# Denominators by one spread product and a wide reciprocal, and an earlier register load

### Which function is being tuned?

```python
# mix: 8 heads of 32, N = 3125; qn, kn normalized, v1 = [1, v], vN = v1 / N
kv_mod = einsum('bhni,bhnj,bhne->bhije', kn, kn, vN)
kv = einsum('bhnd,bhne->bhde', kn, vN)
vsum = jnp.sum(vN, axis=-2)[:, :, None, :]
y = A * einsum('bhni,bhnj,bhije->bhne', qn, qn, kv_mod) \
    + scale**2 * Bc * einsum('bhnd,bhde->bhne', qn, kv) + scale**4 * Cc * vsum
y_norm, y = y[..., :1], y[..., 1:]
y = y / y_norm                       # the denominators of the change
out = transpose(y).reshape(B, N, H * D) @ Wproj.T + bproj
# attention over edges
msg = alpha[:, :, None] * h[src]
out = segment_sum(msg, dst, num_segments=N)
```

### What was edited?

Denominators. Before, TensorE makes them compact at c = 2 (four products 128x4 per column group, L1491); VectorE adds N, inverts 128x16 values and copies them out to 128x512; at c = 3 TensorE transposes these four tiles into bank 5 (L1500), and ScalarE copies them to SBUF. After, one product with the block matrix at c = 2 gives every denominator, already repeated over its 32 rows; ScalarE copies it to SBUF at c = 2 and adds N as a bias; at c = 3 VectorE inverts all 128x512 values in place, before it adds the mixed output of that step. The waits of TensorE for bank 5 follow.

Register. In the feature steps VectorE loads the tile number of the first accumulation ahead of the sums of squares; before, it loaded it behind them.

```diff
+        nodes = sb("nodes", [P, 1])            # filled with float(N)
@@ ScalarE, squares_of_sums
-                if c == 3:
-                    act.wait_ge(s_rb, r + 1)
+                if c == 2:
+                    act.wait_ge(s_dn, r + 1)
                     if r >= 2:
                         act.wait_ge(s_yT, r - 1)
-                    A_.copy(rbc[r % 2][:, 0:w], ps[:, 5, 0:w]).then_inc(s_rbc, 1)
+                    A_.activation(rbc[r % 2][:, 0:w], ps[:, 5, 0:w], ACT.Identity, bias=nodes[:, 0:1]).then_inc(s_rbc, 1)
@@ TensorE
             def denominators(r):
                 w = width(r // KD)
                 pe.wait_ge(s_z16s, r + 1)
-                for j in range(w // P):
-                    last = MM(ps[:, 5, j * QC:(j + 1) * QC], tq[r % 2][:, j * P:(j + 1) * P], blocks[:, 0:P:MD],
-                              start=True, stop=True)
-                last.then_inc(s_dn, 1)
-
-            def spread(r):
-                w = width(r // KD)
-                pe.wait_ge(s_den, r + 1)
-                pe.wait_ge(s_mor, mixed(r, 1))
-                for j in range(w // P):
-                    last = TR(ps[:, 5, j * P:(j + 1) * P], tq[r % 2][:, j * P:(j + 1) * P], identf[:, :])
-                last.then_inc(s_rb, 1)
+                MM(ps[:, 5, 0:w], blocks[:, :], tq[r % 2][:, 0:w], start=True, stop=True).then_inc(s_dn, 1)
...
-                    (gram_products, half_shifts, denominators, spread)[c](r)
+                    if c < 3:
+                        (gram_products, half_shifts, denominators)[c](r)
                 edge_sums(edges(S_A + n))
                 if n < ZR and c >= 2 and r >= KD:
-                    if c == 2:
-                        pe.wait_ge(s_den, r + 1)
-                    else:
-                        pe.wait_ge(s_rbc, r + 1)
+                    pe.wait_ge(s_rbc, r + 1)
+                    pe.wait_ge(s_mor, mixed(r, c - 2))
                     mix_out(mixed(r, c - 2))
@@ VectorE, feature steps
-            def accumulate(b, s):
-                t = dve.value_load(ts_row[0:1, b * SB + s:b * SB + s + 1], min_val=0, max_val=NT - 1)
+            def tile_of(b, s):
+                return dve.value_load(ts_row[0:1, b * SB + s:b * SB + s + 1], min_val=0, max_val=NT - 1)
+
+            def accumulate(b, s, t=None):
+                if t is None:
+                    t = tile_of(b, s)
...
+                first = edges(step)[0:1]
+                tile = tile_of(first[0] - 2, 0) if first and first[0] >= 2 else None
                 if 0 <= t - 1 < NT:
                     summed = squares_a(t - 1)
                     squares_b(t - 1, summed)
-                edge_batches(edges(step)[0:1])
+                edge_batches(first, tile)
@@ VectorE, mixing steps
             def inverses(r):
-                n = width(r // KD) // P * QC
-                dve.wait_ge(s_dn, r + 1)
-                st(V.tensor_scalar(rt[:, 0:n], ps[:, 5, 0:n], float(N), None, ALU.add))
-                st(V.reciprocal(rt[:, 0:n], rt[:, 0:n]))
-                V.tensor_copy(tq[r % 2][:, 0:n * MD].rearrange("p (n c) -> p n c", c=MD), over(rt[:, 0:n], MD)).then_inc(s_den, 1)
+                w = width(r // KD)
+                dve.wait_ge(s_rbc, r + 1)
+                st(V.reciprocal(rbc[r % 2][:, 0:w], rbc[r % 2][:, 0:w]))
...
-                if c == 2:
+                if c == 3:
                     inverses(r)
                 if n < ZR and c >= 2 and r >= KD:
                     add_mixed(mixed(r, c - 2))
```

More of the change, by code:

```diff
@@ L550, in gps_layer @@
         s_dn = sem("denominators_summed")
-        s_den = sem("denominators_read")
         s_ksq = sem("key_squares")
@@ L561, in gps_layer @@
         s_sided = sem("side_products_read")
-        s_rb = sem("inverses_spread")
-        s_rbc = sem("inverses_in_sbuf")
+        s_rbc = sem("denominators_in_sbuf")
         o = 0
@@ L1641, in _ @@
             V.memset(cnt, 0.0)
+            V.memset(nodes[:, :], float(N))
             V.memset(offs, 0.0)
@@ L1900, in accumulate, with edge_batches @@
                 V.tensor_tensor(q, q, ps[:, 6 + s, 0:ACOL], ALU.add).then_inc(s_accd, 1)
-            def edge_batches(batches):
+            def edge_batches(batches, t=None):
                 for b in batches:
@@ L1906, in edge_batches @@
                     if b >= 2:
-                        accumulate(b - 2, 0)
+                        accumulate(b - 2, 0, t)
                     if b >= OB:
@@ L2078, in gram_terms @@
                 if r >= 2:
-                    dve.wait_ge(s_rb, r - 1)
+                    dve.wait_ge(s_dn, r - 1)
                 V.scalar_tensor_tensor(tq[r % 2][:, 0:w], ps[:, 5, 0:w], sk[g][:, 0:1], qT[:, g, b * BW:b * BW + w],
@@ L2086, in quotients @@
                 dve.wait_ge(s_y, r + 1)
-                dve.wait_ge(s_rbc, r + 1)
                 V.scalar_tensor_tensor(yT[b % 2][:, g, 0:w], ps[:, 4, 0:w], sv[g][:, 0:1], rbc[r % 2][:, 0:w],
```

### What does the profiler show before the change?

The page is one execution under the profiler, slowest core; times in us unless marked ns, Lnnn a source line. Parts: engine busy times, 40 slices in busy tenths (PEclk is TensorE's granted clock), DMA queues, the critical chain, the costliest instruction groups (busy, mean ns, idle before and its releaser), DMA issues.

```text
span 1354.7 us, 25698 instructions
## 1 busy us (share of the span) xinstructions
PE 1169.9 (86%) x7992; PEld 851.8 (63%) x7993; DVE 797.6 (59%) x1680; ACT 713.7 (53%) x2419; POOL 741.8 (55%) x690
## 2 busy tenths in 40 slices
PE   5989756778888879999999995557999999999996
PEld 4655433345555555555545564457999999999995
DVE  7789779789999855445454457975323322322321
ACT  2700011599999999777777774331333333333331
POOL 5577302877777777777777775702333333333322
PEclk9989867989999879999999998558999999999998
DMA  6654664333333333333333335951212112212211
GB/s 206 224 163 151 215 217 157 92 107 102 103 103 100 99 101 101 117 102 117 115 116 101 114 113 181 388 201 32 35 35 40 31 34 37 33 33 35 34 22 13
DMA packets 69857, 146.34 MB, mean 108 GB/s; under 512 B 16040, under 2 KB 44028, under 8 KB 68604
## 3 DMA queue, kind: packets, MB, share of 16 engines
q0 software_dynamic: 34688, 74.47, 21.5%
q1 hardware_dynamic: 33292, 67.96, 14.3%
q10 hardware_dynamic: 1776, 2.65, 0.6%
HBM read 125.55 MB, written 20.41 MB: 108 GB/s over the span
## 4 chain that ended last, share of the span: by engine, by line
PE 56%; DVE 22%; ACT 6%; issue 6%; POOL 5%; DMA 2%; DVEq 2%; SPq 1%; POOLq 0%; ACTq 0%
PE ps L1608 15%; PE ps L1618 14%; PE ps L1308 6%; POOL arena L874 5%; ACT arena L1010 5%; DVE arena L1891 4%; PE ps L1246 4%; PE ps L1511 3%; PE ps L1523 3%; PE ps L1215 2%; DVE acc L1900 1%; DVEq L1895 1%; PE ps L1255 1%; DVE arena L1848 1%; PE ps L1469 1%
## 5 line engine op out<-in xcount | busy, mean ns | idle before, releaser
L874 POOL DMA_INDIRECT arena<-h_d,tables x440 | 455.0, 1034 | 135.2 <-issue 129.8
L1010 ACT ACTIVATE arena<-arena 128x64 f32<-128x64 f32 x1280 | 317.5, 337 | 3.2 <-DMA arena<-h_d,tables 3.2
L1308 PE MATMUL ps<-arena 128*128 128x264 f32 x880 | 226.1, 402 | 20.8 <-DVE acc L1900 11.3
L916 POOL DMA_INDIRECT out<-acc,tables x56 | 89.0, 1589 | 254.9 <-DVE acc L2283 241.3
L1608 PE MATMUL ps<-acc 128*128 128x128 f32 x1792 | 211.2, 277 | 0.0
L1608 PEld LDWEIGHTS ps<-acc 128*128 128x128 f32 x1792 | 206.7, 194 | 0.1
L1308 PEld LDWEIGHTS ps<-arena 128*128 128x128 f32 x880 | 163.5, 196 | 64.9 <-issue 33.5
L1618 PE MATMUL ps<-arena,acc 128*128 x896 | 202.5, 379 | 0.0
L1177 ACT ACTIVATE acc<-ps,b_s 128x128 f32<-128x128 f32 x448 | 128.2, 369 | 120.1 <-PE ps L1608 120.0
L1618 PEld LDWEIGHTS ps<-arena,acc 128*128 128x128 f32 x896 | 166.0, 190 | 20.3
L2271 DVE COPY acc<-arena 128x1024 f32 x112 | 80.4, 718 | 121.9 <-PE ps L1608 121.4
(11 more groups left out here) (379 smaller groups left out, 1545.0 us busy)
## 6 DMA issues: line engine op xcount, KB each, us to landing
arena<-dl_d SPq DMA_DIRECT2D x22, 640.0 KB, 7.0
arena<-lo_d SPq DMA_DIRECT2D x16, 656.0 KB, 4.2
arena<-h_d,tables POOLq DMA_INDIRECT x440, 2.8
arena<-in_w SPq DMA_DIRECT2D x4, 1664.0 KB, 11.7
arena<-in_w SPq DMA_DIRECT2D x4, 1632.0 KB, 25.9
arena<-hi_d SPq DMA_DIRECT2D x16, 287.0 KB, 4.8
h_d<-arena SPq DMA_DIRECT2D x25, 128.0 KB, 4.4
xn_d<-acc SPq DMA_DIRECT2D x5, 640.0 KB, 4.4
```

The costliest lines, as they stand in the source:

```text
L874: pool.indirect_dma_start(gb[u][:, k, 0:D], None, h_d, bass.IndirectOffsetOnAxis(tsrc[:, j:j + 1], 0)).then_inc(s_gg[u], 16)
L916: pool.indirect_dma_start(out, bass.IndirectOffsetOnAxis(pidx[:, j:j + 1], 0), ys[j % 2], None, bounds_check=N - 1, oob_is_err=False, comp ...
L1010: ins = A_.activation(v, v, ACT.Copy, scale=wm[:, m + k, h:h + 1])
L1308: last = MM(ps[:, 6 + s, 0:ACOL], oh[b % OB][:, m, :], gb[u][:, m, :], start=(k == 0), stop=(k == TE - 1))
```

### How fast was the old version?

| | |
|---|---|
| time, median of 3 runs | 1358.6 us (1356.19 to 1360.27) |
| profiled execution: time; span | 1356.39 us; 1354.7 us |
| PE / DVE / ACT / POOL busy | 86% / 59% / 53% / 55% |
| chain that ended last | PE 56%, DVE 22%, ACT 6%, issue 6%, POOL 5% |
| gathers L874 | 440, mean 1034 ns, 129.8 us of idle time before them put down to issue |
| L1900, 220 additions | 93.3 us busy, mean 424 ns |

### What was expected?

VectorE was taken to pace the feature steps and TensorE the mixing steps, with the stage ending on GpSimd's gathers. Early load 1 us plus denominators 4 us gave 5 us off, 1353.5 us, range 1345 to 1362 us.

### What happened to the run time?

The kernel needs nearly the same time, 0.26% more.

| | before | after |
|---|---|---|
| time, median of 20 runs each | 1358.5 us (1355.9 to 1360.8) | 1361.7 us (1358.9 to 1366.6) |
| ratio, 95% interval | 1 | 1.0026 (1.0019 to 1.0034) |
| profiled execution: time; span | 1356.4 us; 1354.7 us | 1359.1 us; 1357.4 us |
| feature step, from one one-hot product to its like in the next step | 10.54 us | 9.89 us |
| column group of the mixing steps | 22.62 us | 22.20 us |

A forecast was written before the change was run, and what follows sets the result against it.

The forecast's parts named there:

- the stage ends on the gathers: End of the stage: ScalarE waits 3.15 us for the last gather; other engines' savings count only as far as gathers end earlier.
- 1 us of the early load reaches the end: Feature steps: 12.4 us of VectorE idle time removed over 20 steps, mostly used-up lead since gathers don't follow; 1 us counted.
- gathers seem to collide with VectorE at a fixed phase: Mixing steps: two long gathers, 1.45 and 1.43 us, lie 22.63 us apart, 17 gathers, as long as the column group.
- the ways to the other side: Ways the kernel could become slower, chance 0.16; the strongest had TensorE held up by the reciprocal, 1372 us.
- a column group needs about 0.5 us less of TensorE's time: Mixing steps: transposes go, one wide product replaces eight small ones; 0.6 us less, about 0.5 where neighbours overlap.
- gathers lock on the shorter loop: Mixing steps: gathers keep step with a shorter column group, 12 x 0.5 = 6 us, counted as 4; otherwise nearly nothing.
- The term of -4 us: Mixing steps: the new denominators' saving over 12 full column groups if gathers keep their lock, 6 us, counted as 4.
- the wide reciprocal, at most 4 us: At c = 3 of a column group: falls into VectorE's idle time; bank 5 is wanted again only some 4 us later.
- The strongest way to the other side: Reciprocal ahead of the addition freeing bank 5 holds TensorE up 1 us in each of 14 groups; gathers follow, 1372 us.
- the sum had -5 us: Whole kernel: 1 us from the early load plus 4 us from the column groups, 5 us off, 1353.5 us.

### Why was the prediction wrong?

The main cause: the early register load made the kernel slower by 4.8 us by itself (1362.1 us against 1357.3 us with that half alone), and the new denominators gave back only 2.7 us (1354.6 us with that half alone). The early load did what it is for. VectorE's idle time before the first addition went from 12.4 to 0.5 us, and a feature step from 10.54 to 9.89 us. But the stage ends on GpSimd's gathers, and a gather that starts while VectorE multiplies or compares two SBUF tensors is held until about that instruction's end: 81 of 81 long gathers (over 1.0 us) of the changed kernel from 290 us on started in such an instruction, and none of the 316 that started elsewhere was long. In the shorter step both one-hot products (0.68 us each) began just ahead of a gather, which then took 1.43 to 1.45 us in place of 0.95 us. So a step held seven gathers, where it uses up eight. Over the feature steps the surplus length of the gathers (what each takes over 0.955 us) rose from 6.3 to 15.6 us; the mixing steps got 5.5 us of that back. The last gather started 1.1 us later than before. Behind it came another 1.6 us: TensorE had stood idle for lack of gathered rows, its granted clock had fallen from 1.00 to between 0.50 and 0.69, and the last group of eight products took 3.54 us in place of 2.02 us.

That the slowdown is these collisions, and not the new denominators or VectorE's longer reciprocal, was shown by taking them away: the changed kernel with each one-hot product of two SBUF tensors replaced by four short comparisons of one SBUF tensor took 1344.6 us, 0.94% under the kernel before, and its last gather started 14.4 us earlier. With such comparisons the same early load, which had cost 4.8 us, gains 0.99%, 13 us (denominators as before). What in the comparisons frees the gathers, the missing second SBUF tensor or their shortness, was not held apart.

Point by point:

- That the stage ends on the gathers, and that savings count only as far as they end earlier, was right. It was the reason to give the early load so little.
- That gathers don't follow the faster feature steps, so that 1 us of the early load reaches the end: this is the step that failed. It took the gathers in the feature steps for a stream with a pace of its own, which a faster VectorE leaves alone. But the prediction had noted, for the mixing steps, that gathers seem to collide with VectorE at a fixed phase; a shorter feature step changes that phase too. The term was -1 us and measured +4.8 us. A rise of the surplus wasn't among the ways to the other side.
- That a column group needs about 0.5 us less of TensorE's time was near: 0.42 us (22.62 to 22.20 us). That gathers lock on the shorter loop was right in part: with the denominators alone two long gathers lay 22.18 us apart, 17 gathers, as before at 22.63 us, but in that profiled execution the last gather started only 1.2 us earlier. The term of -4 us measured -2.7 us; with the one-hot collisions gone, the denominators are worth 5 us (ratios 0.9906 against 0.9945).
- That the wide reciprocal, at most 4 us, falls into VectorE's idle time was right. It takes 3.35 us; 33 gathers started in it, and none was long. Doing it twice cost 9 us of some 42 us of extra work, so a first one is near the limit of what fits. The strongest way to the other side, TensorE held up by it, did not come about with one reciprocal; with two it did, with 9.1 us of such waits.
- The time, 1361.7 us, lies just inside the range of 1345 to 1362 us. That is luck: the sum had -5 us, and +3.2 us came of one term with the wrong sign and one that was too large.

The Trainium skill bears on this ("SBUF — State Buffer", section "Who interferes with whom"): it says that a VectorE instruction with two SBUF inputs contends with a GpSimd instruction that reads SBUF, and that one with at most one SBUF input, outside certain modes, doesn't. This case's traces agree on the first: before and after, gathers over 1.0 us started from 290 us on only inside instructions with two SBUF inputs. On the second they agree for the reciprocal (33 gathers, none held), but the comparisons of one SBUF tensor held gathers by up to 0.12 us; whether those ran in such a mode no run shows.

What stays open: why just this phase is held from step to step, rather than drifting, was read from the timelines and not tried by moving the products within a step. A gather held by a 128x512 product ends 0.82 to 0.83 us after that product, wherever in it the gather started, which would set the phase anew in each step; this is argued and not shown.

### What carries over to other kernels?

When one engine's instructions run back to back and set the end, look at what lengthens single ones: line up the long ones with what other engines are running at their start. Where a VectorE instruction that reads two SBUF tensors holds GpSimd's gathers, several short ones with one SBUF tensor and a per-partition scalar held them by 0.12 us at most in the changed kernel. This pays only while VectorE has the time: alone it made the kernel 0.44% slower, and with the early load it made it 0.55% faster than before, with both halves of the change 0.94%. Test the halves of a change alone, since a half that shortens its own loop can still slow the kernel.

### What did the runs show of the hardware that was not expected?

A gather of 128 rows by GpSimd took 0.95 us undisturbed, and up to 1.46 us when it began inside a 0.68 us VectorE product of two SBUF tensors (2.56 us inside one of 2.15 us). Its surplus was what was left of the product at its start, less 0.12 to 0.13 us. The few gathers that began within the first 0.04 us of such a product were not held; the product then took 0.72 to 0.76 us in place of 0.68 us. Products with one input in PSUM, such as the 2.15 us one of the feature steps (46 gathers started in it before, none long), held nothing, nor did the reciprocal of 128x512 values in SBUF. But not every instruction with one SBUF tensor left gathers alone: with the one-hot comparisons and the denominators as before, three gathers that began 0.22 to 0.24 us into the 0.43 us copy of the inverses took 1.01 to 1.03 us. The reciprocal of 128x512 values took 3.35 us and that of 128x128 0.95 us, so 6.3 us for each 1000 columns more. At the end of the stage TensorE stood idle for 2.9 us and then for 1.7 us; its granted clock was 0.50 to 0.69 in this stretch, and eight products took 3.54 us, which take 2.02 us at full clock.
